# Sections of a graph network kernel without weights: quadrant products with the identity against whole-array transposes

### What does this kernel compute?

```python
# x: (16, 512, 64), A = adj: (16, 512, 512)
x = ln(x + (A / clip(A.sum(2), 1)) @ x)                      # MEAN
x = ln(x + (A @ x) @ W.T)                                    # LINEAR
d = A.sum(-1) ** -0.5                                        # CHEB0, CHEB1, CHEB2:
L = eye - d[:, :, None] * A * d[:, None, :]                  # three products with A
T = [eye, L]; T += [2 * L @ T[1] - T[0]]; T += [2 * L @ T[2] - T[1]]
x = ln(x + sum(T[k] @ x @ w2[k] for k in range(4)) + b2)
x = ln(x + A @ (x @ w3) + b3)                                # CONV
```

### Which lines change?

In the five sections without weights, each use is turned by four transposes of 128x128 instead of sixteen 64x64 products with the identity, and writes one PSUM bank of its own instead of half of each of two banks. Its readers wait for this use alone and read that bank.

```diff
+PLAIN = [use for _, uses, _ in SECTIONS if all(step in (MEAN, CHEB0, CHEB1, "x") for step, _ in uses) for use in uses]
...
+        def plain_bank(use):
+
+            unit = unit_of(use)
+            both = two_banks[(len(SINGLES) // 2 + UNITS.index(unit)) % PAIRS_OF_BANKS]
+            return both[:, unit.index(use) * nodes:(unit.index(use) + 1) * nodes]
+
         def wait_filled(engine, use):
 
-            if use in SINGLES:
+            if use in SINGLES or use in PLAIN:
                 engine.wait_ge(bank_filled, fill_count(use))
...
         def graphs_in(use):
 
 
-            if use in SINGLES:
-                return bank_of(use)[:, :].rearrange("p (t g f) -> p g t f", g=2, f=feat)
+            if use in SINGLES or use in PLAIN:
+                bank = bank_of(use) if use in SINGLES else plain_bank(use)
+                return bank[:, :].rearrange("p (t g f) -> p g t f", g=2, f=feat)
...
                 wait_banks(pe, use)
+                if use in PLAIN:
+                    for t in range(tiles):
+                        last = nc.tensor.transpose(plain_bank(use)[:, t * P:(t + 1) * P],
+                                                   x_over_d[q % SLOTS][:, 2 * t:2 * t + 2, :].rearrange("p g f -> p (g f)"),
+                                                   ident[:, :])
+                    last.then_inc(bank_filled, 1)
+                    return
...
-                if s == CHEB2:
+                if use in PLAIN:
+                    wait_banks(pe, use)
+                    pe.wait_ge(pt_copied, product_count(s, q))
+                    for t in all_tiles:
+                        last = nc.tensor.transpose(plain_bank(use)[:, t * P:(t + 1) * P],
+                                                   rows_t_of(s, q)[:, t * P:(t + 1) * P], ident[:, :])
+                elif s == CHEB2:
...
+                if use in PLAIN:
+                    nc.scalar.activation(x_t[q % SLOTS][:, :], plain_bank(use), ACT.Copy).then_inc(x_copied, 1)
+                    return
```

### Where does the old version spend its time?

One profiled execution on the slowest core, in us unless ns is written; L12 is line 12 of the kernel. 1 busy time (PEld: TensorE's weight loads), 2 busy tenths in 40 slices (PEclk: granted clock), 3 DMA queues, 4 the chain that ended last, 5 costly groups with the idle time before them and its releaser, 6 DMA issues.

```text
span 242.8 us, 7673 instructions
## 1 busy us (share of the span) xinstructions
PE 229.9 (95%) x3391; PEld 112.3 (46%) x3391; DVE 134.9 (56%) x256; ACT 64.2 (26%) x112; POOL 97.0 (40%) x99
## 2 busy tenths in 40 slices
PE   7599999999999999999999999999999999999870
PEld 7555853444353544545533443444344535355450
DVE  0257878878692546956877766877202213022663
ACT  2335632331221111113122223423212111112320
POOL 1011451598464002245274485787100042222654
PEclk9999999999999999999999999999999999999996
DMA  6997682992029378782000000110000000000023
GB/s 240 387 344 241 236 149 71 216 211 54 0 55 166 91 179 193 161 193 52 19 0 4 0 23 23 46 46 0 3 3 0 5 0 5 0 3 3 8 65 104
DMA packets 40224, 21.85 MB, mean 90 GB/s; under 512 B 19936, under 2 KB 38400, under 8 KB 40192
## 3 DMA queue, kind: packets, MB, share of 16 engines
q1 hardware_dynamic: 39296, 20.95, 34.2%
q10 hardware_dynamic: 832, 0.39, 0.6%
q0 software_dynamic: 64, 0.03, 0.1%
HBM read 19.27 MB, written 2.10 MB: 88 GB/s over the span
## 4 chain that ended last, share of the span: by engine, by line
PE 87%; DMA 3%; POOL 3%; DVE 1%; issue 1%; ACT 1%; SPq 1%; POOLq 1%; ACTq 0%
PE pt L567 67%; PE two_banks L607 14%; PE two_banks L522 4%; DMA a_rows<-in_adj_dram 3%; POOL rstd L1041 3%; PE two_banks L596 2%; ACT pt_sb L705 1%; PE two_banks L578 1%; DVE y L849 1%; DVE var_eps L855 1%; SPq L443 1%; PE two_banks L534 1%; POOLq L116 1%; POOL rstd L1097 0%; SPq L455 0%
## 5 line engine op out<-in xcount | busy, mean ns | idle before, releaser
L1041 POOL TENSOR_TENSOR rstd<-var_eps,minus_half 128x8 f32<-128x8 f32 x31 | 50.5, 1642 | 121.0 <-DVE var_eps L862 62.2
L567 PE MATMUL pt<-at,z 128*64 128x512 f32 x384 | 86.1, 595 | 0.0
L567 PE MATMUL pt<-at,xf 128*64 128x512 f32 x240 | 54.3, 595 | 0.0
L567 PEld LDWEIGHTS pt<-at,z 128*64 128x64 f32 x384 | 26.9, 137 | 50.1 <-issue 49.5
L705 ACT ACTIVATE pt_sb<-pt 128x512 f32<-128x512 f32 x31 | 18.5, 596 | 71.2 <-PE pt L567 67.6
L567 PEld LDWEIGHTS pt<-at,xf 128*64 128x64 f32 x240 | 16.7, 137 | 30.8 <-issue 30.3
L888 DVE TENSOR_TENSOR z<-two_banks,inv_sum 128x512 f32<-128x512 f32 x16 | 10.5, 685 | 36.1 <-PE two_banks L607 35.8
L567 PE MATMUL pt<-at,centred 128*64 128x512 f32 x128 | 29.2, 598 | 0.0
L814 DVE STREAM_TRANSPOSE at<-a_rows 128x512 f32<-128x512 f32 x36 | 23.2, 686 | 4.4 <-DMA a_rows<-in_adj_dram 4.3
L725 ACT ACTIVATE square<-y 128x512 f32<-128x512 f32 x23 | 14.4, 633 | 31.6 <-DVE y L849 16.5
L876 DVE TENSOR_TENSOR xf<-y,rstd 128x512 f32<-128x512 f32 x16 | 14.2, 890 | 11.2 <-POOL rstd L1041 11.2
(11 more groups left out here) (84 smaller groups left out, 208.7 us busy)
## 6 DMA issues: line engine op xcount, KB each, us to landing
a_rows<-in_adj_dram SPq DMA_DIRECT2D x5, 1024.0 KB, 8.3
a_rows<-in_adj_dram SPq DMA_DIRECT2D x20, 256.0 KB, 7.1
a_rows<-in_adj_dram SPq DMA_DIRECT2D x32, 128.0 KB, 3.4
a_rows<-in_adj_dram SPq DMA_DIRECT2D x4, 512.0 KB, 6.0
centred<-in_x_dram SPq DMA_DIRECT2D x11, 128.0 KB, 4.9
out_dram<-z SPq DMA_DIRECT2D x7, 128.0 KB, 2.6
centred<-in_x_dram SPq DMA_DIRECT2D x20, 32.0 KB, 3.0
out_dram<-z SPq DMA_DIRECT2D x20, 32.0 KB, 1.6
```

The source lines that it names most:

```text
L567: last = nc.tensor.matmul(pt[n % 2][g * feat:(g + 1) * feat, :], source[:, g * tiles + c, :], at[q % AT_SLOTS][:, g, c, :], start=(c == 0) ...
L1041: nc.gpsimd.tensor_tensor(cols_of(rstd, q), cols_of(var_eps, q), minus_half[:, :], ALU.pow)\
```

### How long did it take before?

| what | value |
|---|---|
| time, median of 3 runs | 242.54 us (242.42 to 242.73) |
| the profiled execution's own time | 244.86 us |
| its span in the trace | 242.8 us |
| TensorE matmul (PE) busy | 229.9 us, 95% of the span |
| VectorE (DVE) busy | 134.9 us, 56% |
| GpSimd (POOL) busy | 97.0 us, 40% |
| ScalarE (ACT) busy | 64.2 us, 26% |
| granted clock of TensorE, mean | 0.99 |
| share of TensorE in the chain that ended last | 87% |
| of this, line 567 (products) / line 607 (folds) / line 596 ("x") | 67% / 14% / 2% |

### What was expected?

The prediction took TensorE to bound the kernel where the change acts: about 0.5 us saved over 18 uses, at most 0.2 us given back over five sections, so 0.3 to 0.5 us off 242.54 us; 242.15 us, range 241.65 to 242.6 us.

### Did it help?

The kernel needs nearly the same time, 0.42% more.

The changed kernel takes 243.65 us (median of 7 runs, 243.04 to 244.94) beside 242.54 us of the kernel before (242.34 to 242.73): a ratio of 1.0042, 95% interval 1.0024 to 1.0059. It is slower, by some 0.4%.

A forecast was written before the change was run, and what follows sets the result against it.

The forecast's parts named there:

- What it said of the folds: Sections without weights: four contiguous transposes take 0.44 us against 0.47 us per use, about 0.5 us less over 18 uses.
- the contiguous form: Existing whole-array transposes with their source in contiguous rows: four take 0.44 us, against 0.48 us at the strided adjacency's pace.
- Its term for going over from a product to a transpose: Start of each section without weights: 0.19 us against about 0.15 us to quadrants, at most 0.2 us back over five.
- its way to a slower kernel: Changed sections: transposes at 0.48 us for four plus dearer starts add 0.43 us, giving 242.97 us; slower by over 0.2%: 0.06.
- only the time in which TensorE streams the folds counts: Around sections without weights, TensorE alone is on the chain; earlier readers free VectorE and ScalarE time nobody waits for.
- 28 fewer matmul records for each use bring little: In the changed uses, both forms keep the array for nearly the same time: 0.03 us less for each use.

### Why was the prediction wrong?

**What it said of the folds held.** It took a use of four contiguous transposes at 0.44 us against 0.47 us for sixteen quadrant products, and 0.3 to 0.5 us less over 18 uses in five sections. Measured along the chain, the five sections fell from 9.22 to 8.62 us, 0.60 us less, and the weight loads of the new transposes take 140 to 141 ns, as those of the contiguous form that it went by. Its term for going over from a product to a transpose, at most 0.2 us given back over the five sections, was not borne out: the first use of a section takes 0.59 us, 0.15 us over the steady 0.44 us, the same extra as before (0.62 against 0.47 us). Nor did its way to a slower kernel come true, transposes at 0.48 us.

**The step that failed** is "only the time in which TensorE streams the folds counts", and with it "28 fewer matmul records for each use bring little". TensorE's time also held waits for its own instructions, which the prediction put at nothing. The records that fall away shift all that comes behind them in TensorE's instruction stream, and in this kernel the place at which its blocks of 256 instructions begin costs time. The main cause of the slower kernel, as far as the traces show it, is that TensorE, its operands ready, stands for 1.08 us at the last matmul of a fold section near 200 us that the change doesn't touch, and 0.18 us in another, until the next block of 256 of its instructions is there; the kernel before stands 0.42 us in all. The saving of 0.60 us and 0.84 us more of standing make 0.24 us in the trace, which is the growth of the stretch in which TensorE works nearly without a gap (from the first LINEAR product to the last product but one) from 193.22 to 193.45 us.

**That it is the position and not the transposes** is shown by the runs that moved it. The kernel before, with all its quadrant products and 16 empty instructions added near the start, took 244.18 us beside 242.53 us, with a stand of 1.59 us at the same last matmul and one of 0.50 us elsewhere. The changed kernel with 32 empty instructions added lost that stand and got two others, 1.69 and 1.46 us, at multiples of 256 instructions from the old one. In the traces, that stretch less its stands is 192.80 to 192.83 us in three kernels with quadrant products everywhere, without and with 16 or 64 instructions added, and 192.19 to 192.23 us in five traces with the change or 17 of its 18 uses: that is the saving, 0.6 us, and the rest is standing. And with one use of 18, worth 0.03 us, set back to quadrant products, so that 56 instructions came back, the kernel took 241.65 us beside 243.3 us for the full change and 242.72 us for the kernel before, and its trace had no stand at all.

**Sizes that stay open.** The first timing shows 1.11 us, the traces 0.23 us in the stretch and 0.3 us in the span, and the second timing of the same kernel a ratio of 1.0014 with an interval that includes 1. The two executions that were traced took 244.86 and 244.94 us themselves, nearly the same. So the stands explain why the saving did not come, and 0.24 us of the loss; where the other 0.9 us of the first timing lies, no trace shows. Longer stands in the timed runs are possible, as the kernel before with 16 empty instructions had 1.59 us at the same matmul, but two traces of the changed kernel have the same stretch, 193.45 us. What did differ from trace to trace is the time ahead of it: the first LINEAR product began at 35.29 us in the kernel before, at 35.21 and 34.17 us in the two traces of the changed kernel, and at 32.96 us with 17 uses changed, while TensorE's instructions up to there are the same in all. That this made the rest is not shown either.

**Why a boundary hurts in one place and not in another** can be read from when blocks came. A block arrives as one packet of 16 KB. Where the block before it began 64 instructions into a fold section, the next block's packet started behind the section's start, and the 256 instructions were done in 1.87 us, before it could be used: it was so in the full change and in the kernel before with 16 empty instructions added. Where it began 8 in, with 17 of the 18 uses changed, the packet had started 1.1 us before the section, and the same 256 instructions in 1.87 us brought no stand. That the packet starts early because TensorE's instructions are read ahead of their execution is an argument from this order, not shown by itself. The small stands are not covered by it: ahead of the one of 0.18 us near 100 us, 256 instructions took 5.21 us, but the next block's packet started only 2.3 us into them. What sets the start of a packet stays open.

### What carries over to other kernels?

Where an engine is busy without a gap and runs stretches of hundreds of very short instructions, count its instructions: a change of a few dozen anywhere ahead can, as here, move a stand of one to one and a half microseconds into such a stretch or out of it, more than a small saving is worth. In the profile it looks like "issue" ahead of an instruction that has all it needs, in code that was not changed, and a distance of a multiple of 256 records from one stand to the next speaks for it; a few empty instructions put ahead of it, with the trace read again, test it. Before such a change is dropped, it is worth trying it with a little less or more of itself; here 17 uses of 18 were faster than none and than all.

### What did the runs show of the hardware that was not expected?

The stands and the packets that ended them, taken from the DMA records of the traces (us; the wait is from the packet's end to TensorE's next instruction; "16 added" means 16 instructions without work, added near the start; records are counted from 0):

```
kernel                  record   packet started, ended   TensorE went on   wait
the change                1985         97.16     98.63            100.21   1.58
the change                4801        200.11    201.03            202.54   1.51
before                    5825        201.41    202.33            203.82   1.49
the change, 64 added      1729         93.02     94.27             95.74   1.47
before, 64 added          2497        102.71    103.66            104.94   1.28
before, 16 added          5057        179.39    180.35            181.69   1.34
before, 16 added          5825        199.03    200.32            201.67   1.35
the change, 32 added      1729         89.82     90.83             92.21   1.38
the change, 32 added      2497        109.53    110.92            112.15   1.23
17 of 18 (no stand)       4801        195.62    197.00            198.64   1.64
```

At each stand TensorE goes on 1.2 to 1.6 us after a packet of 16 KB ended that itself took 0.9 to 1.5 us; what fills the time from the packet's end on, no trace shows. So a block needed 2.2 to 3.1 us from the packet's start to its use, and a fold section of quadrant products runs 256 instructions in 1.87 us. The Trainium skill, "Runtime: NRT & Kernel Launch", section "Instruction fetch mechanics", says that the stream is fetched in 16 KiB blocks of 256 instructions, the next while the current one runs; the 16 KB packets and the stands at multiples of 256 agree. The Trainium skill says in the same section that the cost of crossing a block boundary is "mostly hidden"; the traces agree for most boundaries, the changed kernel showing two stands at 23 of them, but here the cost was not hidden everywhere, in stands of 0.18 to 1.69 us, and there the measurement decides.

64 instructions that only wait on a semaphore already set are not free on TensorE: with them the gap between its matmuls ahead of the first product was 5.6 us (7.12 to 12.68) instead of the 2.6 in the changed kernel, and the granted clock behind it was 0.50 from 12 to 16 us, 1.2 of the 2.4 GHz, where the changed kernel had 1.00. Together that made the first LINEAR product 4.5 us later than in the trace of the changed kernel.
